# Last stage of an attention and feed-forward kernel: quantised activations turned by transposing transfers instead of TensorE

### What does this kernel compute?

```python
def _quant_act(x):
    scale = 127.0 / jnp.clip(jnp.max(jnp.abs(x), axis=-1, keepdims=True), EPS, None)
    return jnp.clip(jnp.round(x * scale), -128.0, 127.0) / scale
def _bitlinear(x, w):
    return jnp.einsum('bsi,oi->bso', _quant_act(x), _quant_weight(w))
def _L1_ffn_ref(x, w1, w2):                      # 128 -> 512 -> 128
    h = jax.nn.gelu(_bitlinear(x, w1), approximate=False)
    return _bitlinear(h, w2)
...
x = x + _L0_xattn_ref(_layernorm(x), ctx_1024, ctx_1024, ...)
x = x + _L0_ffn_ref(_layernorm(x), ...)          # experts, two per token
x = x + _L1_xattn_ref(_layernorm(x), ctx_1024, ctx_1024, ...)
x = x + _L1_ffn_ref(_layernorm(x), w1, w2)
```

### Which lines change?

VectorE still scales and adds MAGIC, into one f32 buffer in place of two. A new VectorE operation subtracts MAGIC and writes the integers as bf16. SyncE then issues four 128x128 transposing transfers for the hidden tile and one for the input tile, SBUF to SBUF, and TensorE waits for their semaphores. The five TensorE transposes and the two ScalarE copies are gone.

```diff
@@ block.sync, after the load of cT
+                if ts.has(HI):
+                    t, p = ts.at(HI)
+                    sp.wait_ge(hi_done, t + 1)
+                    ge(sp, y_mm, t - 1)
+                    for c in range(FC):
+                        sp.dma_start(hiT[p][:, c, :], hi[p][:, c, :], transpose=True).then_inc(hi_turned[p], 16)
+                if ts.has(XI):
+                    t, p = ts.at(XI)
+                    sp.wait_ge(xi_done, t + 1)
+                    ge(sp, h_mm, t - 1)
+                    sp.dma_start(xiT[p][:, :], xi[p][:, :], transpose=True).then_inc(xi_turned[p], 16)
...
@@ block.tensor
-                    pe.transpose(ps_x[:, P:2 * P], xf[p][:, :], ident).then_inc(xi_mm, 1)
...
-                    pe.wait_ge(hiT_done, t + 1)
+                    pe.wait_ge(hi_turned[p], 16 * FC * (ts.lap(RES) + 1))
...
-                    for c in range(FC):
-                        last = pe.transpose(ps_r[:, 1, P * c:P * c + P], hf[p][:, P * c:P * c + P], ident)
-                    last.then_inc(hi_mm, 1)
...
-                    pe.wait_ge(xiT_done, t + 1)
+                    pe.wait_ge(xi_turned[p], 16 * (ts.lap(HID) + 1))
@@ block.scalar
-                    act.activation(xiT[p][:, :], ps_x[:, P:2 * P], ACT.Copy, bias=-MAGIC).then_inc(xiT_done, 1)
...
-                    act.activation(hiT[p][:, :, :], ps_r[:, 1, :].rearrange("p (c n) -> p c n", c=FC), ACT.Copy, bias=-MAGIC).then_inc(hiT_done, 1)
@@ block.vector, after the second half of the keys and of the mix
-                    v.tensor_scalar(hf[p][:, :], hid[p][:, :], qs2[p][:, :], MAGIC, ALU.mult, ALU.add).then_inc(hi_done, 1)
+                    hf_got = steps.mark(v.tensor_scalar(hf[:, :], hid[p][:, :], qs2[p][:, :], MAGIC, ALU.mult, ALU.add))
...
+                if ts.has(HI):
+                    t, p = ts.at(HI)
+                    steps.passed(hf_got)
+                    ge(v, hi_turned[p], 16 * FC * ts.lap(HI))
+                    v.tensor_scalar(hi[p][:, :, :], hf[:, :], -MAGIC, None, ALU.add).then_inc(hi_done, 1)
...
-                    v.tensor_scalar(xf[p][:, :], xln4[:, :], qs[p][:, :], MAGIC, ALU.mult, ALU.add).then_inc(xi_done, 1)
+                    xf_got = steps.mark(v.tensor_scalar(xf[:, :], xln4[:, :], qs[p][:, :], MAGIC, ALU.mult, ALU.add))
...
+                if ts.has(XI):
+                    t, p = ts.at(XI)
+                    steps.passed(xf_got)
+                    ge(v, xi_turned[p], 16 * ts.lap(XI))
+                    v.tensor_scalar(xi[p][:, :], xf[:, :], -MAGIC, None, ALU.add).then_inc(xi_done, 1)
```

More of the change, by code:

```diff
@@ L980, in phase3 @@
         xln4 = sb("p4_xln", [P, D])
-        xf = [sb(f"p4_xf{i}", [P, D]) for i in range(2)]
-        xiT = [sb(f"p4_xiT{i}", [P, D], BF16) for i in range(2)]
-        hid, hf = ([sb(f"p4_{n}{i}", [P, FF]) for i in range(2)] for n in ("h", "hf"))
+        xf, hf = sb("p4_xf", [P, D]), sb("p4_hf", [P, FF])
+        xi, xiT = ([sb(f"p4_{n}{i}", [P, D], BF16) for i in range(2)] for n in ("xi", "xiT"))
+        hid = [sb(f"p4_h{i}", [P, FF]) for i in range(2)]
+        hi = [sb(f"p4_hi{i}", [P, FC, P], BF16) for i in range(2)]
         hiT = [sb(f"p4_hiT{i}", [P, FC, P], BF16) for i in range(2)]
@@ L1000, in phase3 @@
         w_sized, w_mm, w_rounded = sem("w_sized"), sem("w4_mm"), sem("w_rounded")
-        mv4_done, rs4_done, bo_done, xi_done, xi_mm, xiT_done, h_mm, h_done, hi_done, hi_mm, hiT_done, y_mm, y_done = (
-            sem(n) for n in ("mv4_done", "rs4_done", "bo3_done", "xi_done", "xi_mm", "xiT_done", "h4_mm", "h4_done", "hi_done", "hi_mm", "hiT_done", "y4_mm", "y4_done"))
+        mv4_done, rs4_done, bo_done, xi_done, h_mm, h_done, hi_done, y_mm, y_done = (
+            sem(n) for n in ("mv4_done", "rs4_done", "bo3_done", "xi_done", "h4_mm", "h4_done", "hi_done", "y4_mm", "y4_done"))
         am_done, ds_done, am2_done, ds2_done = (sem(n) for n in ("am_done", "ds_done", "am2_done", "ds2_done"))
         st = [sem(f"out_st{i}") for i in range(2)]
+        xi_turned, hi_turned = [sem(f"xi_turned{i}") for i in range(2)], [sem(f"hi_turned{i}") for i in range(2)]
         v_step, g_step, w_step = sem("v_step3"), sem("g_step3"), sem("w_step")
@@ L1062, in turn @@
                         ge(pe, vd_done, 2 * t - 1 + h)
-                        ge(pe, (h_done, hiT_done)[h], t - 1 + (HID, HI)[h])
+                        if h == 0:
+                            ge(pe, h_done, t - 1 + HID)
                         for c in range(4):
@@ L1082, in turn @@
                     pe.wait_ge(xln_done, t + 1)
-                    ge(pe, xiT_done, t - 2 + HID + 1)
                     ge(pe, xT_done, t)
@@ L1258, in turn @@
             def turn(ts):
-                steps.turn(ts, NT, {"max": (0, 2), "am2": (HI, 3), "xi": (XI, 4), "mix": (3, 2), "sum": (0, 1), "st4": (-1, 1)})
+                steps.turn(ts, NT, {"max": (0, 2), "am2": (HI, 4), "xi": (XI, 5), "mix": (3, 2), "sum": (0, 1), "st4": (-1, 1)})
                 def mix(k):
@@ L1325, in turn @@
                     steps.passed(qs2_got)
-                    ge(v, hi_mm, t - 1)
-                    v.tensor_scalar(hf[p][:, :], hid[p][:, :], qs2[p][:, :], MAGIC, ALU.mult, ALU.add).then_inc(hi_done, 1)
+                    hf_got = steps.mark(v.tensor_scalar(hf[:, :], hid[p][:, :], qs2[p][:, :], MAGIC, ALU.mult, ALU.add))
                 if ts.has(1):
@@ L1358, in turn @@
                     steps.passed(qs_got)
-                    ge(v, xi_mm, t - 1)
-                    v.tensor_scalar(xf[p][:, :], xln4[:, :], qs[p][:, :], MAGIC, ALU.mult, ALU.add).then_inc(xi_done, 1)
+                    xf_got = steps.mark(v.tensor_scalar(xf[:, :], xln4[:, :], qs[p][:, :], MAGIC, ALU.mult, ALU.add))
                 if ts.has(3):
```

### Where does the old version spend its time?

How to read it: one execution, slowest core, us unless ns; L and a number is a source line. 1 busy time by engine, 2 the same in 40 slices (tenths; PEclk the granted TensorE clock), 3 DMA queues, 4 the chain that set the end, 5 groups by cost and what they waited for, 6 DMA issues and landing times. The chain is left out here.

```text
span 812.5 us, 24283 instructions
## 1 busy us (share of the span) xinstructions
PE 659.1 (81%) x8364; PEld 543.3 (67%) x8394; DVE 616.6 (76%) x1918; ACT 548.1 (67%) x1250; POOL 465.9 (57%) x613
## 2 busy tenths in 40 slices
PE   0589887877877513799949999999999999999975
PEld 0467676766766301587837878788888888788853
DVE  5399999999999542644456778888888888888883
ACT  0699877977975301466635577777777778777777
POOL 2434466766765662000036787888878888877550
PEclk9999988989988655899979999999999999999985
DMA  6570010110100011244421000000110001100000
GB/s 165 168 260 21 21 33 31 38 39 28 41 27 14 27 39 39 80 126 129 124 60 28 22 23 28 22 25 27 28 28 22 25 25 29 27 26 19 13 8 16
DMA packets 52238, 39.66 MB, mean 49 GB/s; under 512 B 7192, under 2 KB 48792, under 8 KB 51736
## 3 DMA queue, kind: packets, MB, share of 16 engines
q1 hardware_dynamic: 35216, 24.07, 10.1%
q0 software_dynamic: 4096, 8.40, 3.4%
q10 hardware_dynamic: 12808, 5.65, 2.5%
HBM read 25.38 MB, written 12.71 MB: 47 GB/s over the span
## 5 line engine op out<-in xcount | busy, mean ns | idle before, releaser
L484 POOL TENSOR_TENSOR p_pr<-p_pr,p_rc 128x512 f32<-128x512 f32 x64 | 68.5, 1071 | 61.8 <-DVE p_rc L609 60.6
L434 ACT ACTIVATE p_qm<-ps_q,p_bqm,cst 128x128 f32<-128x128 f32 x256 | 92.9, 468 | 0.8
L494 POOL DMA_INDIRECT slots_in<-p_x2k,p_idx x64 | 64.1, 1002 | 35.4 <-POOL p_idx L492 25.7
L1197 POOL DMA_INDIRECT p_gy<-slots_out,p_idx x64 | 70.7, 1105 | 19.1 <-issue 9.8
L1107 PEld LDWEIGHTS p_w<-l_wo,p_oT 128*128 128x128 f32 x512 | 63.3, 200 | 27.0 <-issue 25.3
L1223 POOL TENSOR_TENSOR p_vd<-p_vd,l_bv 128x1024 f32<-128x1024 f32 x32 | 75.5, 2361 | 0.0
L313 PE MATMUL ps_s<-p_kb,p_qm 128*128 128x128 f32 x512 | 73.3, 305 | 0.0
L1107 PE MATMUL p_w<-l_wo,p_oT 128*128 128x128 f32 x512 | 67.6, 288 | 4.6 <-DVE p_y L1355 4.0
L313 PEld LDWEIGHTS ps_s<-p_kb,p_qm 128*128 128x128 f32 x512 | 70.9, 222 | 0.0
L1038 PE MATMUL p_r<-p_cT,l_wk 128*128 128x128 f32 x512 | 70.3, 281 | 0.0
L1229 POOL TENSOR_TENSOR p_vb<-p_vd,p_rc 128x1024 f32<-128x1024 f32 x32 | 61.9, 1934 | 10.6 <-DVE p_rc L1379 5.7
(11 more groups left out here) (206 smaller groups left out, 1873.3 us busy)
## 6 DMA issues: line engine op xcount, KB each, us to landing
p_xe<-slots_in SPq DMA_DIRECT2D x80, 64.0 KB, 1.9
slots_out<-p_ye ACTq DMA_DIRECT2D x80, 64.0 KB, 1.8
p_cT<-in_ctx_twice SPq DMA_DIRECT2D x32, 128.0 KB, 2.1
x_all<-in_x SPq DMA_DIRECT2D x8, 256.0 KB, 6.6
p_cT<-in_ctx_turned SPq DMA_DIRECT2D x32, 64.0 KB, 1.9
out_x<-p_y SPq DMA_DIRECT2D x32, 64.0 KB, 1.5
slots_in<-p_zeros SPq DMA_DIRECT2D x1, 1024.0 KB, 5.1
gu<-in_L_ffn_gate_w SPq DMA_DIRECT2D x1, 1024.0 KB, 6.5
```

Of the source, the lines that this page charges most:

```text
L434: last = act.activation(qm[p][:, :, j, :], ps_q[:, 0, :].rearrange("p (b s) -> p b s", b=2), ACT.Identity, bias=bqm[:, j:j + 1], scale=mas ...
L484: g.tensor_tensor(probs, probs, rc[p][:, 8 * b:8 * b + 8].unsqueeze(2).broadcast_to([P, 8, S]), ALU.mult).then_inc(pr_done, 1)
L494: g.indirect_dma_start(xbuf, bass.IndirectOffsetOnAxis(ap=idx[p][:, k:k + 1], axis=0), x2_kept[p][:, :], None, bounds_check=ZERO - 1, oob_ ...
L1197: g.indirect_dma_start(gy[p][k][:, :], None, ybuf, bass.IndirectOffsetOnAxis(ap=idx[p][:, k:k + 1], axis=0)).then_inc(got[p], 16)
```

### How long did it take before?

| | |
|---|---|
| time, median of 3 runs | 815.68 us (812.63 to 816.02) |
| the profiled execution | 814.3 us, span 812.5 us |
| busy over the span | PE 659.1 us (81%), DVE 616.6 (76%), ACT 548.1 (67%), POOL 465.9 (57%) |
| busy in 600 to 650 us (50 us) | PE 49.29, DVE 41.83, ACT 36.97, POOL 40.63 |
| granted TensorE clock in 600 to 650 us | 1.00 of full speed |
| SyncE's queue in 500 to 700 us | 186.5 us in 18 waits for VectorE's result tile (L1022) |

### Faster or slower?

The kernel now needs 1.7% more time.

The changed kernel took 827.31 us (median of 5 runs, 826.76 to 828.79), the kernel before 814.78 us (5 runs on the same occasions, 812.63 to 816.02). The ratio is 1.0167, with a 95% interval of 1.0153 to 1.0182.

A forecast was written before the change was run, and what follows sets the result against it. TensorE was taken to bound the last stage at 11.16 us a turn. A gain of 0.45 us x 31 = 14 us, less 3 to 5 us in the drain, was to give 804 us, range 794 to 855.

The forecast's parts named there:

- a gain of 14 us in the steady turns: Steady turns of the last stage: 0.45 us gained per turn, times 31, makes 14 us.
- 3 to 5 us in the drain: Drain: each tile's two turns through a queue outlast a transpose and a copy, losing 3 to 5 us.
- TensorE sets the turn: Last stage: the 11.16 us turn runs through TensorE; 0.70 us less work per turn gives a 22 us ceiling.
- The casts on VectorE give back 0.2 to 0.3 us per turn: Steady turns: casts of 0.4 and 0.2 us delay GpSimd's product; 0.2 to 0.3 us per turn return as wait.
- GpSimd's product: Steady turns: it ends 0.95 us before the matmuls reading it; the large cast makes it 0.4 us later.
- The sum of 0.44 and 0.26 us: TensorE's chain per turn: four hidden transposes (0.44 us) and the input transpose (0.26 us) come off, 0.70 us.
- The strongest case for slower: SyncE queue: issues of 1 us or more make the context load late; turn 12.4 us, kernel about 855 us.

### Why was the prediction wrong?

The forecast was 804 us, a gain of 14 us in the steady turns less 3 to 5 us in the drain, the stretch behind the last tile's query matmuls in which the pipeline empties. (From 815.7 us these terms give 805 to 807 us.) Measured was 827.3 us against 814.8 us. **The main cause of the loss is the drain**: it takes 55.4 us where it took 45.3 us, and with the last five tiles turned by TensorE and ScalarE again it takes 45.8 us and the kernel 817.8 us. **The main cause that no gain stood against it is a ring, a closed circle of waits, through ScalarE**, which had only 0.08 us per turn to spare behind TensorE. The steady turns were the larger miss: they were to win 14 us and lost 3.4 us, while the drain was to lose 3 to 5 us and lost 10.1 us.

1. *TensorE sets the turn, so 0.70 us less work on it can give up to 0.70 us per turn.* This step failed. TensorE was the first limit, but ScalarE's ring was as good as level: attention-value matmuls, PSUM copies, two table loads of 1.28 us each, exponentials, value copies, Gelu, and back to the query matmuls, which write the bank that the Gelu reads. In the changed kernel each steady turn waits for it. With every transposition left out, on every engine and in the queue, the turn stayed at 11.30 us; with the hidden matmul moved to another PSUM bank, so that the query matmuls no longer wait for the Gelu, it fell from 11.34 to 10.95 us. The two ScalarE copies that the change took away stood behind the Gelu, outside this ring, so their 0.87 us gave nothing.

2. *The casts on VectorE give back 0.2 to 0.3 us per turn.* The size was right, but by luck: the way was another, and it lay hidden behind the ring. I looked for it in GpSimd's product; it came through the result row: the output matmuls wait for it, and the 0.42 us cast stood ahead of it. With the ring opened, moving the cast behind the row took the turn from 10.95 to 10.67 us.

3. *The sum of 0.44 and 0.26 us, and 0.45 us in each of 31 turns.* The sum was somewhat too large even with TensorE alone on the chain: 11.21 to 10.67 us is 0.54 us per turn. A part of what the removed transposes took passes to their neighbours: the query matmuls' piece of the chain grew from 1.79 us, where it followed a transpose, to 1.98 us. With ring and cast out of the way the steady turns did win 14 us, the figure of the forecast, but as 26 turns of 0.54 us.

4. *3 to 5 us lost in the drain.* The term was too small: 10.1 us were measured, two to three times the estimate. By itself it did not turn the sign, for 14 us of gain would have outweighed it. I priced a turn through the queue loosely. A tile needs four issues in a row of 1.1 to 1.2 us and the landing of the last, 6.0 us, where four TensorE transposes and a copy took 1.8 us. And the tiles stand in line: with no other work to cover it the queue issues the transfers of one tile directly behind those of the tile before and a store, so the last two rows came 6.9 and 5.6 us after the ones before them, the time that the queue takes for one tile. The gaps between the last four result rows were 2.8, 2.9 and 3.0 us wider than before, 8.7 of the 10.1 us. With the transfers left out and the casts kept the drain took 44.4 us, so the casts are not the cause.

5. *The strongest case for slower: an issue of 1 us or more makes the context load late.* Its condition came true (1.23 us) and its effect did not. I had paired the load with the key matmuls of the turn before: in the kernel before, the load of 618.07 us was read at 634.86 us, not at 623.6 us, so it had 16.8 us and not 5.6 us until its reader. In the changed kernel 10.3 us of this are left (614.60 to 624.86 us), and the steady turn did not become 12.4 us. (By the forecast's own figures five issues of 0.43 us would have left 1.35 of 3.5 us, not less than 1 us.) That 827.3 us lies within the stated range of 794 to 855 us is luck: the upper end stood there for this late load, which never came.

On what a transposing transfer costs, the Trainium skill (Advanced Engine Details and Errata, section X-Bar Transpose) says that on this chip they are as fast as regular ones. This trace does not agree for small ones: 1.23 us on the queue against 0.43 us for the context load. The table of the Trainium skill (VectorE: DVE Perf Modes, section The three transpose paths) has 1309 ns for 128x128 in bf16 by transfer and 390 ns on TensorE; the 1.23 us that an issue takes on the queue is near the first, but from issue to landing the trace has a median of 2.4 us, and a reader waits for the landing. One f32 transpose on TensorE took 0.27 us here.

### What carries over to other kernels?

Before work is taken off the engine that sets the turn, look for the next ring: follow, for each instruction of that engine, when its last wait had been released, and let the smallest spare time, here 0.08 us, be the ceiling of the gain as long as that wait stands. A transfer that hides in a full pipeline is bare in the drain; price the last tiles by themselves, with the issues of all of them in series on the queue plus one landing, and keep the short path for them if it is cheap to keep. When one limit is opened, the next stands close: here ring, cast and TensorE lay within 0.7 us of one another. The two repairs were not run together: the kernel with ring and cast out of the way took 813.0 us with a drain of 59.4 us, and if its drain fell to the 45.8 us of the kernel with the last five tiles on TensorE, it would take about 799 us. That is an estimate from these numbers.

### What did the runs show of the hardware that was not expected?

From the start of the attention-value matmuls to ScalarE's copy of their result took 1.32 us on the mean before and 1.47 us in the changed kernel. It was still 1.43 us with no transposing transfer at all, so these are not its main cause; what is, stays open (the casts on VectorE were in both of these kernels, and no run left them out of the steady turns), and with it most of the 0.13 us by which the turn grew.

A small VectorE operation can take as long as a GpSimd operation beside it. In the timeline of the kernel before, 765 to 813 us, at the start of the drain:

```profile
773.62 2.36 POOL L1223 TENSOR_TENSOR p_vd<-p_vd,l_bv 128x1024 f32<-128x1024 f32 x1
...
773.88 2.18 DVE L1360 TENSOR_SCALAR p_xf<-p_xln,p_qs 128x128 f32<-128x128 f32 x1
```

The scaling of 128x128, otherwise 0.28 us, ended 0.08 us after GpSimd's addition. In the kernel with the cast behind the result row the cast fell into this place and took 1.89 us instead of 0.42 us. Not every operation is held so: beside the same addition in a steady turn of the kernel before (608.06 to 610.42 us) VectorE's addition, reciprocal and statistics (L1375, L1379, L1383, L1384) took their usual 0.18 to 0.29 us. Whether the two share a path to memory was not tried.
